# First attention: negated maxima turned in one transpose per head pair, moved as rows by DMA, and a unit's steps ordered by a table

### What does this kernel compute?

```python
q = _layernorm((x @ Wq.T).reshape(N, L, H, D).transpose(0, 2, 1, 3), gq, bq)
k = _layernorm((x @ Wk.T).reshape(N, L, H, D).transpose(0, 2, 1, 3), gk, bk)
scores = jnp.einsum('nhld,nhmd->nhlm', q, k) * SM_SCALE
scores = jnp.where(causal, scores, NEG)
attn = jax.nn.softmax(scores, axis=-1)
out = jnp.einsum('nhlm,nhmd->nhld', attn, v)
return out.transpose(0, 2, 1, 3).reshape(N, L, EMB) @ Wo.T + bo
```

### Which lines change?

The negated maxima of a head pair go into a small tile `neg` (head, high or low part, token tile: 32 columns) in place of two columns of the query stack. One transpose turns it into 32 rows of 128, ScalarE copies these to `negT`, and the SyncE queue moves for each head 16 rows of 128 into two rows of the turned query stack `qT`, in 8 KB. The first scores of a unit wait for these moves. GpSimd no longer clears the two columns, and its wait before it builds a query stack is on the stack's own turn. The order of the steps of a unit comes from the table `UNIT`: each letter takes the next step of a kind (s scores, v values, o copy of the output, b its turn back, m maxima and peaks of the next unit, n "neg" of the next unit, q projections, p their norms, k stacks of the unit after it, x what `beside` places there).

```diff
...
+    UNIT = ("mmsxmxqmmsmpsxmqmsmvmpsspmvssmvvxoxmsmbsmvmsmx"
+            "mxsmvmsbxsmsvmsxsmvsmxkmvsmkmkxmvmnmsvmmkvxon")
+
+    def beside(b, g):
+
+        at = [[] for _ in range(NS)]
+        if g == 0 and b:
+            for k, step in ((4, ("turn", b - 1, 0)), (5, ("project", b - 1, 0, 0)), (6, ("project", b - 1, 0, 1)),
+                            (6, ("turn", b - 1, 1)), (7, ("project", b - 1, 1, 0)), (8, ("project", b - 1, 1, 1))):
+                at[k].append(step)
+        if g == 0 and b + 1 < B:
+            for k, step in enumerate(moments(b + 1)):
+                at[k + 1].append(step)
+        if g == 1 and b + 1 < B:
+            for i, step in enumerate(xn_tiles(b + 1)):
+                at[i // 2].append(step)
+            at[6].append(("tokens", b + 1, 0))
+            at[8].append(("tokens", b + 1, 1))
+        if g == 1:
+            at[9].append(("bias", b))
+        return at
+
     def period(n):
 
-        b, g = divmod(n, NG)
         more = n + 1 < UNITS
         ahead = n + 2 < UNITS
-        main = []
-        for k in range(NS):
-            main += scores(n, k)
-            if ahead and k < 2:
-                main += [("qkv", n + 2, k)]
-            if ahead and k in (1, 2):
-                main += [("spread", n + 2, k - 1)]
-            if ahead and k == 3:
-                main += [("norm", n + 2)]
-            if k == 1 and n:
-                main += [("back", n - 1, 1)]
-            if k == TILES + 4:
-                main += [("back", n, 0)]
-            if k >= 2:
-                main += [("values", n, k - 2)]
-            if k == TILES + 1:
-                main += [("out", n, 0)]
-            if g == 0 and b and k in (5, 7):
-                main += [("turn", b - 1, (k - 5) // 2)]
-            if g == 0 and b and k in (6, 8):
-                main += [("project", b - 1, (k - 6) // 2, i) for i in range(2)]
-            if g == 0 and b + 1 < B and k > 1:
-                main += moments(b + 1)[k - 2:k - 1]
-            if g == 1 and b + 1 < B and k < 4:
-                main += xn_tiles(b + 1)[2 * k:2 * k + 2]
-            if g == 1 and b + 1 < B and k in (6, 7):
-                main += [("tokens", b + 1, k - 6)]
-            if g == 1 and k == 8:
-                main += [("bias", b)]
-        end = len(main)
-        main += stacks(n + 2, 0) + [("values", n, NS - 2)] + stacks(n + 2, 1) + [("values", n, NS - 1), ("out", n, 1)]
-        if not more:
-            return main
-        fill = both_maxima(n + 1)
-        out = spread(main, fill, end)
-        at = out.index(("peak", n + 1, 0, 3))
-        later = [i for i, s in enumerate(out) if i > at and s[0] == "scores"][2]
-        return out[:later] + [("neg", n + 1, 0)] + out[later:] + [("neg", n + 1, 1)]
+        line = {
+            "s": [step for k in range(NS) for step in scores(n, k)],
+            "v": [("values", n, k) for k in range(NS)],
+            "o": [("out", n, x) for x in range(2)],
+            "b": [("back", n, 0)],
+            "m": both_maxima(n + 1) if more else [],
+            "n": [("neg", n + 1, e) for e in range(PAIRS)] if more else [],
+            "q": [("qkv", n + 2, x) for x in range(2)] if ahead else [],
+            "p": [("spread", n + 2, 0), ("spread", n + 2, 1), ("norm", n + 2)] if ahead else [],
+            "k": stacks(n + 2, 0) + stacks(n + 2, 1),
+        }
+        before = [[("back", n - 1, 1)]] if n else [[]]
+        aside = beside(*divmod(n, NG))
+        out = []
+        for kind in UNIT:
+            if kind == "x":
+                out += aside.pop(0)
+            elif kind == "b" and before:
+                out += before.pop()
+            elif line[kind]:
+                out.append(line[kind].pop(0))
+        return out
 
...
         mx = sb("mx", [P, TB, HG])
         edge = sb("edge", [P, CHUNK])
         neglo = sb("neglo", [P, TB, HG])
+        neg = sb("neg", [P, PAIRS, 2, 2, TB])
+        negT = sb("negT", [4 * TB, PAIRS, P], F32R)
         prob = sb("prob", [P, PROBS, HG, QC])
         oT = sb("oT", [P, 2, QC])
         rden = sb("rden", [P, 2, TILES, HG])
...
         s_built = sem("a_stack_built")
         s_first = sem("a_first_k_stack_built")
         s_neg = sem("a_negmax_ready")
+        s_row = [sem(f"a_negmax_rows{e}_moved") for e in range(PAIRS)]
         s_pv = sem("a_prob_used")
         s_oT = sem("a_oT_ready")
         s_bias = sem("a_bias_added")
...
             hi2, lo = (DH, 2 * DH) if side else (2 * DH, DH)
             eng.tensor_copy(st[:, :, 0:DH].bitcast(F32R), one)
             eng.tensor_copy(st[:, :, hi2:hi2 + DH].bitcast(F32R), one)
-            if side == 0 and u > 1:
-                eng.memset(st[:, :, 3 * DH:3 * DH + 2], 0.0)
             eng.drain()
             return eng.tensor_tensor(st[:, :, lo:lo + DH], one, st[:, :, 0:DH], ALU.subtract)
 
...
                 for y in (dram["mid"], out):
                     sp.dma_start(y[TOKENS:TOKENS + CAP, :].rearrange("(t p) d -> p t d", p=P), zeros[:, :, 0:D]
                                  ).then_inc(s_clear, 16)
+                for step in ORDER:
+                    if step[0] == "neg":
+
+                        u, e = step[1:]
+                        copied(sp, step)
+                        for h in range(2):
+                            at = KC * h + 3 * DH
+                            sp.dma_start(qT[at:at + 2, u % 3, e, :].bitcast(F32).rearrange("p (t n) -> p t n", t=TB),
+                                         negT[2 * TB * h:2 * TB * (h + 1), e, :].bitcast(F32)).then_inc(s_row[e], 16)
+                for e in range(PAIRS):
+                    sp.wait_ge(s_row[e], 32 * UNITS)
                 sp.wait_ge(s_clear, 16 * (E_N + 2))
 
             WLOADS = 9 * 16
...
                             if side:
                                 copied(pool, ("stack", u - 1, 3))
                             elif u > 1:
-                                copied(pool, ("neg", u - 2, 1))
+                                copied(pool, ("stack", u - 2, 2))
                             build(pool, u, side)
                             pool.drain().then_inc(s_built, 1)
                     elif what == "bias":
...
                         pair = mxp[:, :, 2 * e:2 * e + 2, :]
                         mine = mx[:, :, 2 * e:2 * e + 2]
                         rest = neglo[:, :, 2 * e:2 * e + 2]
-                        st = qs[:, u % 2].rearrange("p t (h n) -> p t h n", n=KC)[:, :, 2 * e:2 * e + 2, :]
+                        hi, lo = (neg[:, e, :, i, :].rearrange("p h t -> p t h") for i in range(2))
                         dve.drain()
                         if i == 0:
                             v.tensor_tensor(mine, pair[:, :, :, 0], pair[:, :, :, 1], ALU.max)
                         elif i == 1:
-                            v.tensor_scalar(st[:, :, :, 3 * DH].bitcast(F32R), mine, -1.0, None, ALU.mult)
+                            v.tensor_scalar(hi.bitcast(F32R), mine, -1.0, None, ALU.mult)
                         elif i == 2:
-                            v.tensor_tensor(rest, st[:, :, :, 3 * DH], mine, ALU.add)
+                            v.tensor_tensor(rest, hi, mine, ALU.add)
                         else:
-                            v.tensor_scalar(st[:, :, :, 3 * DH + 1].bitcast(F32R), rest, -1.0, None, ALU.mult).then_inc(s_neg, 1)
+                            v.tensor_scalar(lo.bitcast(F32R), rest, -1.0, None, ALU.mult).then_inc(s_neg, 1)
                     elif what == "back":
 
                         u, x = step[1:]
...
                     elif what == "neg":
 
                         u, e = step[1:]
-                        s.copy(qT[:, u % 3, e, :], src).then_inc(s_act, 1)
+                        if u:
+                            act.wait_ge(s_row[e], 32 * u)
+                        s.copy(negT[:, e, :], src[0:4 * TB, 0:P]).then_inc(s_act, 1)
                     elif what == "scores":
 
                         u, k, x = step[1:]
...
 
                         u, e = step[1:]
                         pe.wait_ge(s_neg, 2 * u + e + 1)
-                        for t in range(TB):
-                            last = pe.transpose(dst[:, t * P:(t + 1) * P], qs[:, u % 2, t, e * P:(e + 1) * P], ident[:])
-                        last.then_inc(s_wide, 1)
+                        pe.transpose(dst[0:4 * TB, 0:P], neg[:, e].rearrange("p h l t -> p (h l t)"), ident[:]).then_inc(s_wide, 1)
                     elif what == "scores":
 
                         u, k, x = step[1:]
...
                         diag = kt * P >= qc * QC
                         pairs = PAIRS // parts(k)
                         if k == 0:
-                            copied(pe, ("neg", u, x))
+                            pe.wait_ge(s_row[x], 32 * (u + 1))
                         for y in range(pairs):
                             e = x * pairs + y
                             for h in range(2):
```

### What did one profiled run look like?

One profiled execution on the slowest core, in us unless ns is written; L12 is line 12 of the kernel. 1 busy time (PEld: TensorE's weight loads), 2 busy tenths in 40 slices (PEclk: granted clock), 3 DMA queues, 4 the chain that ended last, 5 costly groups with the idle time before them and its releaser, 6 DMA issues. The chain is left out here.

```text
span 4079.7 us, 55078 instructions
## 1 busy us (share of the span) xinstructions
PE 3499.5 (86%) x21412; PEld 2544.7 (62%) x21412; DVE 2554.2 (63%) x4350; ACT 2217.1 (54%) x2873; POOL 1044.8 (26%) x924
## 2 busy tenths in 40 slices
PE   4888888888999999996767767777766999999998
PEld 3444454446888889996333333333323888889998
DVE  4666555654443345554999999999996443335564
ACT  1555555554322234442998899889995332224443
POOL 3322223210012201123473272363320002210121
PEclk7889998999999999998777878887777999999999
DMA  3000000001001014332000000000001001012332
GB/s 118 1 1 1 1 1 1 1 1 63 6 24 37 30 41 115 97 89 74 1 1 0 1 1 1 1 1 1 1 1 62 6 7 42 26 49 87 89 93 53
DMA packets 86805, 124.88 MB, mean 31 GB/s; under 512 B 7767, under 2 KB 73257, under 8 KB 86544
## 3 DMA queue, kind: packets, MB, share of 16 engines
q1 hardware_dynamic: 68880, 100.18, 7.3%
q0 software_dynamic: 17664, 21.17, 3.1%
HBM read 85.15 MB, written 42.55 MB: 31 GB/s over the span
## 5 line engine op out<-in xcount | busy, mean ns | idle before, releaser
L1846 DVE TENSOR_TENSOR b_w<-b_w 128x2048 f32<-128x2048 f32 x256 | 583.5, 2310 | 23.9 <-ACT b_w L1924 15.9
L1883 ACT ACTIVATE b_w<-b_ring 128x1024 f32<-128x1024 f32 x512 | 481.8, 1049 | 94.3 <-PE b_ring L1966 93.7
L1924 ACT ACTIVATE b_w<-b_w 128x2048 f32<-128x2048 f32 x256 | 468.1, 1898 | 1.4
L1396 ACT ACTIVATE f2hid<-f2ring 128x512 f32<-128x512 f32 (+2 forms) x256 | 132.6, 518 | 577.4 <-PE f2ring L1476 560.4
L1396 ACT ACTIVATE f1hid<-f1ring 128x512 f32<-128x512 f32 (+2 forms) x256 | 132.6, 518 | 576.6 <-PE f1ring L1476 559.5
L1954 PE MATMUL b_acc<-b_w,b_vg 128*32 128x512 f32 x2048 | 319.9, 705 | 127.8 <-DVE b_w L1846 126.7
L1314 DVE TENSOR_TENSOR f2hid<-f2hid,f2ring 128x512 f32<-128x512 f32 (+2 forms) x256 | 150.1, 586 | 439.7 <-ACT f2hid L1396 439.6
L1314 DVE TENSOR_TENSOR f1hid<-f1hid,f1ring 128x512 f32<-128x512 f32 (+2 forms) x256 | 150.1, 587 | 439.0 <-ACT f1hid L1396 438.9
L620 ACT ACTIVATE a_prob<-a_wide 128x1024 f32<-128x1024 f32 (+1 forms) x320 | 293.0, 944 | 221.5 <-PE a_wide L726 151.8
L518 DVE CUSTOM_DVE_ANT_0 a_deep<-a_deep,a_edge 128x128 f32<-128x128 f32 (+3 forms) x512 | 241.5, 514 | 218.0 <-PE a_deep L696 215.3
L1790 DVE TENSOR_SCALAR b_w<-b_w 128x2048 f32<-128x2048 f32 x256 | 324.8, 1314 | 31.0 <-ACT b_w L1883 30.6
(11 more groups left out here) (342 smaller groups left out, 7017.5 us busy)
## 6 DMA issues: line engine op xcount, KB each, us to landing
X<-expert_in SPq DMA_DIRECT2D x16, 650.0 KB, 5.0
expert_in<-a_zeros SPq DMA_DIRECT2D x8, 650.0 KB, 10.4
X<-in_x SPq DMA_DIRECT2D x4, 1024.0 KB, 10.0
x_mid<-X SPq DMA_DIRECT2D x8, 512.0 KB, 3.2
f1raw_x<-in_rd SPq DMA_DIRECT2D x4, 1024.0 KB
f1raw_xf<-in_rg SPq DMA_DIRECT2D x4, 1024.0 KB, 4.9
f1raw_xf<-in_ru SPq DMA_DIRECT2D x4, 1024.0 KB, 7.0
f1raw_g<-in_rg SPq DMA_DIRECT2D x4, 1024.0 KB, 4.8
```

Of the source, the lines that this page charges most:

```text
L1396: s_eng.activation(hid[:, s % 2, 0:n], slot(step)[:, 0:n], ACT.Silu).then_inc(s_silu, 1)
L1846: v.tensor_tensor(one(m), one(m), one(m), ALU.mult).then_inc(s_wts, 1)
L1883: s.activation(w[:, m, 2 * pair:2 * pair + 2, :].rearrange("p h n -> p (h n)"), slot(at + pair), ACT.Ln, scale=SHEP_EPS ** -2).then_inc(R. ...
L1924: s.activation(one(m), one(m), ACT.Sigmoid, scale=-0.5).then_inc(s_sig, 1)
```

### What were the times without the change?

| | before |
|---|---|
| time, median of 3 runs | 4082.97 us (4077.39 to 4085.25) |
| the profiled execution | 4081.54 us, span 4079.7 us |
| TensorE, matmuls busy | 3499.5 us (86%) |
| VectorE busy | 2554.2 us (63%) |
| ScalarE busy | 2217.1 us (54%) |
| GpSimd busy | 1044.8 us (26%) |
| granted TensorE clock, mean | 0.908 of full speed |

### What did the forecast say?

The prediction took TensorE to bound the first attention. Transposes 31.8 us and waits 14.0 us saved, less 8 us for DMA stalls and 2 us for the order, gave about 36 us less: 4047 us, range 4015 to 4086 us.

### Did it help?

The edit saved 2.8% of the run time.

The change made the kernel faster: 3969.45 us (median of 4 runs, 3962.53 to 3976.30) against 4084.11 us for the kernel before in the same comparison, a ratio of 0.9718 with a 95% interval of 0.9692 to 0.9744. The prediction was 4047 us with a range of 4015 to 4086 us. The sign was right, and the gain was three times the forecast one: 115 us in place of 36 us.

What follows compares the result with a forecast made beforehand.

Steps and rivals of the forecast that it cites:

- The fewer transposes: First attention, TensorE: 14 of 16 transposes of negated maxima go from each of 16 units, 224 fewer, 31.8 us less.
- The waits before the first scores of a unit: First attention, TensorE: 10.2 us for the full-width copy and 3.8 us for the last peak step go, 14.0 us less.
- A stall of about 0.5 us per unit for the rows moved by DMA: Start of each unit's scores: waiting for the DMA of 8 KB per head costs about 0.5 us, 8 us in all.
- the cover: About 4 us of TensorE work in the table between a unit's last transpose and the first score that needs it.
- The forecast's way to the other side: Rows land after 5.5 us, passing the cover by about 2.5 us per unit, 40 us; plus VectorE waits, 4092 us; slower 0.14.
- its priced terms: Within the 4092 us case: rows passing the cover cost 40 us over 16 units; added waits for VectorE got no price.
- The order: First attention: the denser order of steps may catch more waits for VectorE, a cost of no more than 2 us.

### Why was the prediction right in its sign and wrong in its size?

The main cause is the order of the steps. With the new order alone, old transposes, old copies and no DMA, the kernel took 3985.8 us against 4079.2 us: 93 us of the 115 us. With it TensorE waits less for VectorE between the products for the row maxima (61 us instead of 92 us) and before the scores (2 us instead of 22 us), and its granted clock is higher (0.97 instead of 0.91). The new way for the negated maxima alone, in the old order, made the kernel slower, at 4149.4 us. It pays only on top of the order, by some 16 us more (3985.8 to 3969.5 us, medians of two comparisons; 22 us in the profiles, by the start of the next layer). Medians of different comparisons are uncertain against each other by some 5 us.

- **The fewer transposes, forecast at 31.8 us: right in kind, a little too large.** The group went from 35.6 to 9.4 us, 26 us less. Where 224 transposes of a constant were put back beside the new ones, the kernel took 3994.1 us, 25 us more than the change. The forecast took the old mean of 0.142 us for the 32 that remain; alone among other work they take 0.29 us each.
- **The waits before the first scores of a unit, forecast at 14 us less because the copy becomes small: about right in size, wrong in cause.** The idle time before all scores fell from 21.6 to 3.3 us. But with the old full-width copy in the new order it was 2.0 us. The order removed this wait by putting other products between the transpose and the scores. Of the 14 us, 3.8 us were the wait before the transposes, and they did not go at all: they are a single wait before the first unit, from 76 to 80 us in both kernels, and not something that each unit pays.
- **A stall of about 0.5 us per unit for the rows moved by DMA, 8 us in all: too large.** One wait of 2.0 us is left in the whole kernel, in the last unit, where no work for a next unit stands in between. The mechanism is real: in the old order the rows cost 40.0 us in 16 waits of about 2.5 us, and the scores started 3.8 us after the end of the second transpose. What was mis-sized is the cover, forecast at about 4 us: in the changed kernel these scores start 6.5 us after that transpose in most units, without a wait. The forecast's way to the other side, rows that land after the cover is used up (4092 us), showed in the old order only; its priced terms, transposes, copy and rows, give 4077 us, and the other 15 us are for more waits, whose price it did not state.
- **The order, forecast as a cost of 2 us ("may also catch more of the waits for VectorE"): this is the step that failed, in sign and in size; it was worth 93 us.** The profile had shown the opportunity: TensorE waited 91.8 us before the products for the maxima, and VectorE, for which it waited, had 19.6 of 50 us to spare in the window that was read. Two engines that each have time left and yet wait for each other are badly interleaved, and an order can mend that. The forecast read these waits as given. With the new order they fell to 61 us. With the four stacks (groups of eight transposes for a later unit) moved back behind the maxima, and one step of values with them, the waits were 91.2 us again and the kernel took 4011.7 us; with the maxima spread evenly by count over the same other steps they were 92.6 us and the kernel took 4035.1 us. In the old order, two of the stacks put between maxima brought nothing (ratio 0.9997): one placement was not enough, and which places of the whole sequence are needed stays open.
- **The clock, missing from the sum.** The page before showed a mean granted clock of 0.908, and the first attention had 0.91; the window of 700 to 750 us that the forecast read was one of the better ones, at 0.97, where others were down to 0.83. With the order alone the same instructions were busy for 688.7 us in place of 733.6 us, and the granted clock was 0.97. So the gain of the order in that stretch, 98 us (840 to 742 us), is 53 us less idle time and 45 us less busy time: almost half came from TensorE running at 2.4 GHz where it had run at 1.2 GHz. This split is an account from the profiles; no run kept the waits and held the clock.

### What carries over to other kernels?

When the engine that bounds a stage waits in small pieces for an engine that itself has time to spare, price the order of the steps as a lever of its own: the gain can be the waits and, on TensorE, the clock that they cost. Space the steps that need an answer from the other engine by the time of the work between them rather than by the count of steps, and put long steps that need nothing, such as transposes of a later unit, there; here an even spread by count cost 66 us against places set one by one, and no run spaced them by a measured time. A transfer with a latency of microseconds in place of a copy is to be judged together with the order that covers it: here the kernel was 70 us slower without that order, and with it the transfer cost 2.0 us of waits and saved 224 transposes.

### What did the runs show of the hardware?

Short waits were enough to bring the granted clock down. The view of waits of the kernel before, TensorE's matmuls before the maxima (who waited for whom: us in total, times, longest us):

```profile
PE a_deep L696 <- DVE a_mxp L518: 45.6, 78, 1.8
PE a_deep L696 <- DVE a_mxp L521: 44.5, 69, 1.3
```

None of these 147 waits is longer than 1.8 us, nor is any other gap of TensorE in the timeline from 100 to 940 us, and yet about 151 us of the stage passed at 1.2 GHz. Over the eight kernels the clock goes with the idle time of the first attention, though not in strict proportion (idle us from the windows; time at 1.2 GHz worked out as twice the missing clock times the window):

| kernel | idle us | clock | about us at 1.2 GHz |
|---|---|---|---|
| order alone | 53 | 0.97 | 45 |
| the change | 54 | 0.96 | 58 |
| the change, transposes' work put back | 57 | 0.97 | 45 |
| the change, stacks behind the maxima | 84 | 0.94 | 91 |
| the change, maxima even by count | 101 | 0.94 | 94 |
| before | 106 | 0.91 | 151 |
| before, two stacks between maxima | 106 | 0.91 | 151 |
| the DMA of rows in the old order | 143 | 0.85 | 269 |

More work on TensorE did not lower its clock: 224 transposes that nobody reads left it at 0.97. The Trainium skill ("TensorE: Matmul & The Clock Gate", section "A second HAM failure mode: psum-queue depth-cycling") describes this kind of loss: a kernel that cycles through PSUM banks idles briefly between groups of matmuls, and the clock swings between its two levels. The traces here agree: the waits are for VectorE to free PSUM slots, of which there are three and each step of the maxima takes two, and the same eight products took 1.06 us or 1.93 us.

The second attention, whose code is the same in both kernels, took 8.6 us longer in the profile after (from its first transpose to that of the last layer, 1211.6 us before and 1220.2 us after). This is most of why the span fell by less than the first attention's 119 us (the next layer's first transpose starts at 945.9 us before and at 827.3 us after). It does not follow from the change: over the eight kernels' profiles the same stretch took 1211.6 to 1220.3 us, 1212.8 us in the changed kernel with the transposes' work put back and 1219.2 us with the rows moved by DMA in the old order. A difference of under 10 us between two profiles can come from there alone; why it varies was not tried.
